# Expert layers written out, a gather ring of twelve, unit lengths inside the norm pass, and a mean summed by chunk

## The chip, the cores and the metric

The kernel runs on one core of one Trainium2 chip. The metric is the device time of one execution in microseconds, the median of several runs. The kernel before took 1501.07 us (median of three runs, 1496.75 to 1501.87).

## The reference, cut to what matters

Four images of 128 channels and 32 x 32 pixels pass through eight steps; each normalises the channels of every pixel and adds its result to x. Odd steps are expert layers, even steps are image operations. The steps that the change touches:

```
t = t + L0_ffn(ln(t))        # step 1: 8 experts, each token goes to its best 2
t = t + L1_ffn(ln(t))        # step 3: 8 gelu experts, all computed, weighted by a gate
t = t + L2_ffn(ln(t))        # step 5: 8 three-layer experts; the gate comes from mean(x, images)
x = x + L3_conv(ln_c(x))     # step 6: clusters
t = t + L3_ffn(ln(t))        # step 7: 8 experts of width 512, best 2 per token

def _ln_c(v, eps=1e-6):      # over the 128 channels of a pixel
    return (v - mean) / sqrt(var + eps)
def _L3_conv_ref(feature, ...):
    xn = l2norm(feature, axis=1)               # feature / max(|feature|, 1e-12)
    sa = softmax(conv2d(xn, conv_up_w, conv_up_b, 1), axis=1)
    ...
def _L2_ffn_ref(x, ...):
    feat = jnp.mean(x, axis=0)                 # over the four images
    w = softmax(feat @ Wr + br)
```

Everything is float32. Step 6 divides the normalised channels of a pixel by their own length; normalised and centred channels differ only by a factor per pixel, so both lengths follow from the variance.

## The kernel before

**Order of work.** x lies in SBUF as 128 channels by 4096 pixels, in 8 chunks of 512. Each engine has one queue, written out in program order step by step, and semaphores tie the queues together. Nothing plans at run time: an engine that waits holds all that is behind it in its queue.

**The norm** (`norm_pe`, `norm_act`, `norm_dve`, L252 to L282). For chunk i TensorE takes the mean off into bank i % 4 (`take_mean_off`, L226, two passes), ScalarE squares it (L241), TensorE averages the squares into bank 4 + i % 2 (`variance_pe`, L237), ScalarE takes Ln (L246) and Exp(-0.5 ..) (L250), and VectorE multiplies into `flat` (L278). TensorE's order is: chunk i + 2 centred, then the variance of chunk i. From chunk 4 on, centring waits until VectorE has read the bank of four chunks before.

**Steps 1 and 7, sparse experts.** 71 tiles of 128 token slots. GpSimd gathers the rows of a tile from HBM by an indirect DMA into a ring of `GATHER_RING` = 8 slots (L967) and scatters results by another (L972); both are issued from its one queue (`tiles_pool`):

```
for j in range(GATHER_RING):
    gather(j)
for j in range(NST):
    scatter(j)                       # waits until VectorE has written result j
    if j + GATHER_RING < NST:
        gather(j + GATHER_RING)      # waits until TensorE has read the slot's last rows
```

TensorE turns the rows (L835), multiplies into the hidden layer (L843), turns that (L851) and multiplies back (L860); VectorE writes the result (L940, L942) into a ring of 4 slots, from which the scatter reads. After the last scatter the results are read back and summed.

**Step 3** (`experts_pe`, `experts_act`, `experts_dve`). For each chunk and each of 8 experts: a product (L612), Gelu on ScalarE (L639), a product (L618), then VectorE adds a bias and scales by the gate (L656) and adds to x (L665). The gates of a chunk are spread over the partitions by DMAs from SP's queue (L574): half a buffer for even chunks, half for odd ones; a half is loaded again when its chunk's last scale is done. All four queues run this as a loop of 4 rounds of two chunks, 16 expert steps a round, and within a round the products are issued one step ahead:

```
with pe.Fori(0, NCH // 2) as c:
    for q in range(2 * E):
        hidden(c, q // E, q % E, 0)
        if q:
            result(c, q - 1)
    ...
    result(c, 2 * E - 1)
```

**Step 5** (`dense_pe`, `dense_act`, `dense_dve`): the same with three products per expert step (L1127, L1132, L1137), two Relus between them (L1146, L1151) and the same scale and add, in the same kind of loop. Its gate needs the mean of the four images: after the norm, `dense_setup_dve` (five small operations) and `dense_feat_dve` add the images as three adds of 1024 columns (L1176 to L1178) and scale (L1179); TensorE then makes the logits (L464), the gate follows, and only then the first product.

**Step 6, clusters.** After the norm a second pass over the 8 chunks finds the unit vectors: ScalarE squares `flat` (L1941), TensorE averages (L1874), VectorE bounds the result from below (L1984, `longer`), ScalarE takes Ln and Exp (L1929, L1931) and VectorE multiplies (L1994), counted by the semaphore `c6.unit`. TensorE turns each unit chunk as it comes (`rows6_pe`, L1406, 32 transposes), GpSimd copies it into a padded image (L1397), and then the 3 x 3 convolution starts (L1414).

Of the kernel before, what the change touches and what calls it, by code (L numbers as in the profile page):

```python
# [32 lines left out]
E = 8  # L33
# [22 lines left out]
GATHER_RING, SCATTER_RING, COMBINE_RING = 8, 4, 4  # L56
# [42 lines left out]
def metaformer(nc, a, out, first=0, last=8):  # L99
    ctx = ExitStack()  # L100
    with ctx:
# [474 lines left out]
        def gates_sync(sp, m):  # L576
# [17 lines left out]
            with sp.Fori(1, NCH // 2) as c:  # L594
                for u in range(2):

                    sp.wait_ge(gate_scaled, c * (2 * E) + (m.q0 + CREDIT - (1 - u) * E))
                    gates_load(sp, m, u, bass.ds(c * (2 * CH) + u * CH, CH))

        def experts_pe(pe, m):
            M = m.M
            norm_done(pe, m.s)

            def hidden(c, u, e, n):
                g = ((u * E) + e) * M + n
                h0, hn = m.hidden[n]

                pe.wait_ge(hid_ready, c * (2 * E * M) + (m.g0 + g + 1))  # L610
                at = bass.ds(c * (2 * CH) + u * CH, CH)
                nc.tensor.matmul(ps[g % BANKS][0:hn, :], m.w1[:, e, h0:h0 + hn], flat[:, at], start=True, stop=True).then_inc(hidden_ready, 1)  # L612

            def result(c, q):
                pe.wait_ge(gate_scaled, c * (2 * E) + (m.q0 + q + 1))
                for n, (h0, hn) in enumerate(m.hidden):
                    pe.wait_ge(hid_ready, c * (2 * E * M) + (m.g0 + q * M + n + 1 + BANKS))
                    mm = nc.tensor.matmul(ps[6 + q % 2][:], m.w2[0:hn, q % E, n, :], hid[0:hn, q % 2, n, :], start=n == 0, stop=n == M - 1)  # L618
                mm.then_inc(y_ready, 1)

            with pe.Fori(0, NCH // 2) as c:
                for q in range(2 * E):
                    hidden(c, q // E, q % E, 0)
                    if q:
                        result(c, q - 1)
                    for n in range(1, M):
                        hidden(c, q // E, q % E, n)
                result(c, 2 * E - 1)

        def experts_act(act, m):  # L630
            M = m.M
            with act.Fori(0, NCH // 2) as c:
                for q in range(2 * E):
                    for n, (h0, hn) in enumerate(m.hidden):
                        g = q * M + n
                        act.wait_ge(hidden_ready, c * (2 * E * M) + (m.g0 + g + 1))
                        if n == 0:
                            act.wait_ge(gate_scaled, c * (2 * E) + (m.q0 + q + 1))
                        nc.scalar.activation(hid[0:hn, q % 2, n], ps[g % BANKS][0:hn, :], ACT.Gelu, bias=m.b1[:, q % E, n:n + 1]).then_inc(hid_ready, 1)  # L639

        def scale_dve(dve, m, c, q):

            for n, (half, lo, hi) in enumerate(GATE_PARTS):
                if (half, lo) == (q // E, q % E):
                    if m.kind == "dense":
                        dve.wait_ge(gates_in[n], m.gates_in0 + 16)
                    else:
                        dve.wait_ge(gates_in[n], c * 16 + (m.gates_in0 + 16))
            dve.wait_ge(y_ready, c * (2 * E) + (m.q0 + q + 1))
            dve.wait_ge(added[m.s], c * (2 * E) + (q + 1))  # L650
            u, e = q // E, q % E
            b2 = m.bo if m.kind == "dense" else m.b2
            if b2 is None:
                ins = nc.vector.tensor_tensor(scaled[:, q % 2], ps[6 + q % 2][:], gate_bc[:, u, e, :], ALU.mult)
            else:
                ins = nc.vector.scalar_tensor_tensor(scaled[:, q % 2], ps[6 + q % 2][:], b2[:, e:e + 1], gate_bc[:, u, e, :], ALU.add, ALU.mult)  # L656
            ins.then_inc(gate_scaled, 1)

        def add_dve(dve, m, c, q):

            dve.wait_ge(gate_scaled, c * (2 * E) + (m.q0 + q + 1 + CREDIT))
            if q % E:
                dve.wait_ge(added[m.s], c * (2 * E) + (q + CREDIT))
            xi = xT[:, bass.ds(c * (2 * CH) + (q // E) * CH, CH)]
            nc.vector.tensor_tensor(xi, xi, scaled[:, q % 2], ALU.add).then_inc(added[m.s], 1)  # L665

        def experts_dve(dve, m):
            M = m.M
            with dve.Fori(0, NCH // 2) as c:
                for q in range(2 * E):  # L670
                    if q:
                        scale_dve(dve, m, c, q - 1)
                        if q >= 2:
                            add_dve(dve, m, c, q - 2)
                scale_dve(dve, m, c, 2 * E - 1)
                add_dve(dve, m, c, 2 * E - 2)
                add_dve(dve, m, c, 2 * E - 1)
# [442 lines left out]
        def dense_pe(pe, m):  # L1120
            norm_done(pe, m.s)
            with pe.Fori(0, NCH // 2) as c:
                for q in range(2 * E + 2):
                    if q < 2 * E:
                        u, e = q // E, q % E
                        pe.wait_ge(hid_ready, c * (2 * E) + (m.g0 + q + 1 + BANKS - CREDIT))
                        nc.tensor.matmul(ps[q % 2][:], m.w[0][:, e, :], flat[:, bass.ds(c * (2 * CH) + u * CH, CH)], start=True, stop=True).then_inc(hidden_ready, 1)  # L1127
                    if 1 <= q <= 2 * E:
                        r = q - 1
                        pe.wait_ge(hid_ready, c * (2 * E) + (m.g0 + r + 1 + BANKS))  # L1130
                        pe.wait_ge(m.act2, c * (2 * E) + (r + 1))
                        nc.tensor.matmul(ps[2 + r % 2][:], m.w[1][:, r % E, :], hid[:, r % 2, 0, :], start=True, stop=True).then_inc(m.hidden2, 1)  # L1132
                    if q >= 2:
                        r = q - 2
                        pe.wait_ge(m.act2, c * (2 * E) + (r + 1 + CREDIT))
                        pe.wait_ge(gate_scaled, c * (2 * E) + (m.q0 + r + 1))
# [1301 lines left out]
```

## Time and profile before

| what | us |
|---|---|
| median of three runs | 1501.07 (1496.75 to 1501.87) |
| the profiled execution | 1504.58 |
| its span, first to last instruction | 1502.8 |
| mean granted clock of TensorE | 0.868 of full speed |
| busy: TensorE / VectorE / ScalarE / GpSimd | 78% / 54% / 48% / 40% of the span |
| chain that ended last, by engine | PE 42%, POOL 20%, DVE 13%, issue 11%, DMA 7%, ACT 6% |

Times in the rows further down are microseconds from the start of the span. In the profile PE is TensorE, PEld its weight loads, DVE VectorE, ACT ScalarE, POOL GpSimd, SPq the queue of SP. The sparse stages lie at about 468 to 657 and 1284 to 1475, step 3 at 738 to 862, step 5's norm and layer at 933 to 1137, and step 6 from 1133 on.

### The profile page before, as it was taken

The page shows a single profiled execution, that of the slowest core. Times are in us where ns is not written, and L with a number is a line of the kernel's source. Part 1 is how long each engine was busy: PE and PEld are TensorE (multiplying, and loading weights), DVE is VectorE, ACT ScalarE, POOL GpSimd, SP SyncE. Part 2 cuts the span into 40 slices and gives each one's busy share as a digit, 9 for nine tenths or more (in the row PEclk, how much of TensorE's full clock was granted, in tenths as well). Part 3 has the DMA queues.
Part 4 walks back from the last instruction along what each step waited for, and adds up shares of the span by engine and source line. Part 5 has one row for each costly group of instructions (what it writes and reads, how often), then busy time and mean ns, then how long its engine had stood idle before and what let it go on. Part 6 is the DMA issues. An engine that isn't in the chain of part 4 may idle for free.

```text
span 1502.8 us, 19722 instructions
## 1 busy us (share of the span) xinstructions
PE 1178.3 (78%) x5315; PEld 725.0 (48%) x5315; DVE 817.1 (54%) x1961; ACT 724.0 (48%) x1548; POOL 595.8 (40%) x605
## 2 busy tenths in 40 slices
PE   7475767664676999967599978699997786899994
PEld 2354545544455766643334445344442345566663
DVE  2897687777766333336567735355454337433333
ACT  5444433433355444437334466555657355454543
POOL 4777777777303777750000001000000000577773
PEclk9687778766587999989799999799998896799996
DMA  7778778769310111146575500210001101111115
GB/s 209 228 229 272 233 251 270 224 204 308 116 56 24 50 52 49 50 115 181 141 173 144 87 1 1 70 43 0 0 0 70 57 1 56 36 49 51 52 51 173
DMA packets 118058, 164.48 MB, mean 109 GB/s; under 512 B 23764, under 2 KB 81256, under 8 KB 117485
## 3 DMA queue, kind: packets, MB, share of 16 engines
q0 software_dynamic: 32128, 93.24, 20.1%
q1 hardware_dynamic: 85551, 69.60, 17.0%
q8 instruction: 45, 0.74, 0.2%
q10 hardware_dynamic: 288, 0.52, 0.1%
q14 instruction: 46, 0.38, 0.1%
HBM read 143.68 MB, written 20.54 MB: 109 GB/s over the span
## 4 chain that ended last, share of the span: by engine, by line
PE 42%; POOL 20%; DVE 13%; issue 11%; DMA 7%; ACT 6%; SPq 0%; DVEq 0%; ACTq 0%; POOLq 0%
POOL arena L2360 12%; POOL arena L967 4%; PE bank L1127 4%; PE bank L843 4%; PE bank L1137 4%; DMA arena<-x_rows,sparse_index 3%; PE bank L1132 3%; PE bank L860 3%; PE bank L618 3%; POOL y_rows L972 3%; PE bank L612 3%; DVE spare L2091 3%; PE bank L226 3%; PE bank L237 2%; PE bank L851 2%
## 5 line engine op out<-in xcount | busy, mean ns | idle before, releaser
L2360 POOL DMA_INDIRECT arena<-quad_table,index x256 | 251.6, 983 | 88.0 <-issue 74.3
L2091 DVE SCALAR_TENSOR_TENSOR spare<-arena,corner,spare 128x128 f32<-128x128 f32 x768 | 225.8, 348 | 75.6 <-ACT spare L1645 68.6
L967 POOL DMA_INDIRECT arena<-x_rows,sparse_index x142 | 137.8, 971 | 225.4 <-DVE sparse_index L823 182.7
L843 PE MATMUL bank<-wbig,arena 128*128 x426 | 170.2, 509 | 0.0
L972 POOL DMA_INDIRECT y_rows<-scaled,sparse_index x142 | 143.5, 1011 | 58.1 <-issue 39.3
L1541 PE MATMUL bank<-hid,deform_w 128*128 128x128 f32 x558 | 114.7, 391 | 43.4 <-ACT hid L1655 43.4
L1645 ACT ACTIVATE spare<-arena,corner 128x128 f32<-128x128 f32 x256 | 85.1, 394 | 106.4 <-DMA arena<-quad_table,index 82.4
L860 PE MATMUL bank<-wbig,hid 128*128 (+1 forms) x994 | 134.5, 275 | 0.0
L1541 PEld LDWEIGHTS bank<-hid,deform_w 128*128 128x128 f32 x558 | 107.1, 296 | 53.6 <-ACT hid L1655 53.6
L1535 PE MATMUL bank<-ident,spare 128*128 128x128 f32 x279 | 57.0, 336 | 94.0 <-DVE spare L2091 93.8
L860 PEld LDWEIGHTS bank<-wbig,hid 128*128 128x128 f32 (+1 forms) x994 | 122.1, 192 | 0.4 <-issue 0.2
L1183 POOL MEMSET xpad<- 128x4624 f32 x1 | 4.0, 3951 | 253.9 <-DVE xT L1855 253.9
L1397 POOL COPY xpad<-hid 128x512 f32<-128x512 f32 x8 | 4.9, 617 | 230.7 <-DVE hid L1994 230.7
L656 DVE SCALAR_TENSOR_TENSOR scaled<-bank,moe_bo,arena 128x512 f32<-128x512 f32 x64 | 48.0, 750 | 85.7 <-PE bank L1137 85.6
L1535 PEld LDWEIGHTS bank<-ident,spare 128*128 128x128 f32 x279 | 36.7, 168 | 115.7 <-DVE spare L2091 85.8
L926 DVE TENSOR_TENSOR hid<-silu,bank 128x341 f32<-128x341 f32 x71 | 36.3, 511 | 98.5 <-ACT silu L895 97.2
L665 DVE TENSOR_TENSOR xT<-xT,scaled 128x512 f32 x128 | 87.2, 681 | 0.6
L900 ACT ACTIVATE hid<-silu 128x512 f32<-128x512 f32 x71 | 44.7, 630 | 88.0 <-DVE silu L931 88.0
L906 ACT COPY hid<-bank 128x384 f32<-128x384 f32 (+1 forms) x142 | 74.3, 523 | 22.9 <-PE bank L851 22.3
L1146 ACT ACTIVATE hid<-bank,moe_bias,moe_scale 128x512 f32<-128x512 f32 x64 | 49.8, 777 | 63.0 <-PE bank L1127 62.7
L843 PEld LDWEIGHTS bank<-wbig,arena 128*128 128x128 f32 x426 | 71.3, 194 | 15.5 <-issue 1.9
L851 PE MATMUL bank<-ident,hid 128*128 128x128 f32 x497 | 78.2, 274 | 0.8 <-ACT hid L906 0.7
(329 smaller groups left out, 2230.6 us busy)
## 6 DMA issues: line engine op xcount, KB each, us to landing
arena<-gates_dram SPq DMA_DIRECT2D x5, 2048.0 KB, 14.4
arena<-gates_dram SPq DMA_DIRECT2D x5, 1280.0 KB, 13.1
wbig<-_L_conv_embedding_inputs SPq DMA_DIRECT2D x16, 392.0 KB, 6.7
quad_table<-rowmaj SPq DMA_DIRECT2D x16, 256.0 KB, 4.9
arena<-quad_table,index POOLq DMA_INDIRECT x256, 3.8
x_rows<-rowmaj SPq DMA_DIRECT2D x16, 256.0 KB, 2.3
xpad<-y_rows SPq DMA_DIRECT2D x16, 256.0 KB, 3.3
flat<-y_rows SPq DMA_DIRECT2D x16, 256.0 KB, 3.8
```

The costliest lines, as they stand in the source:

```text
L665: nc.vector.tensor_tensor(xi, xi, scaled[:, q % 2], ALU.add).then_inc(added[m.s], 1)
L843: mm = nc.tensor.matmul(ps[1 + 2 * part + j % 2][:, 0:wide], t_.x[:, j % 2], wbig[:, at], start=True, stop=True)
L851: mm = nc.tensor.transpose(ps[5][:, n * TILE:(n + 1) * TILE], t_.hid[:, j % 2, n * TILE:(n + 1) * TILE], ident[:])
L860: mm = nc.tensor.matmul(ps[6 + j % 2][:, 0:C], t_.hidT[0:hn, j % 2, n * TILE:(n + 1) * TILE], w2, start=n == 0, stop=n == M - 1)
L906: nc.scalar.copy(t_.hidT[:, j % 2, 0:M * TILE], ps[5][:, 0:M * TILE]).then_inc(t_.turned_sb.sem, 1)
L967: nc.gpsimd.indirect_dma_start(out=t_.xin[:, j % GATHER_RING], out_offset=None, in_=m.x_rows, in_offset=row).then_inc(t_.gathered[j % GATH ...
L972: nc.gpsimd.indirect_dma_start(out=m.y_rows, out_offset=row, in_=t_.y[:, j % SCATTER_RING], in_offset=None, bounds_check=2 * N - 1, oob_is ...
L1535: mm = nc.tensor.transpose(ps[TR[k // 4]][:, (k % 4) * TILE:(k % 4 + 1) * TILE], d.sample[:, u, k, :], ident[:])
L1541: mm = nc.tensor.matmul(ps[YB][:, 0:TILE], d.w[:, k, :], d.sampleT[:, u, k, :], start=k == 0, stop=k == TAPS - 1)
L1645: ins = nc.scalar.activation(d.sample[:, u, k, :], quads(u, k)[:, 0:C], ACT.Copy, scale=d.corner[:, 0, at:at + 1])
L2091: ins = nc.vector.scalar_tensor_tensor(dst, src, w, dst, ALU.mult, ALU.add)
L2360: nc.gpsimd.indirect_dma_start(out=quads(u, k), out_offset=None, in_=d.table[t // IT], in_offset=row).then_inc(d.gathered[u][k // 3], 16)
```

## The change

- `GATHER_RING` goes from 8 to 12 (for both sparse steps).
- Steps 3 and 5 lose their loops on all queues: 64 expert steps in a row, with waits on constants. The order within the row is the one that the loop had inside a round, now without an end at each round: TensorE's next product is issued before the last result of the former chunk. SP's gate loads wait for the same counts as before.
- Step 5's mean is summed by chunk between the norm's multiplications: six adds of 512 columns and a scale. `dense_setup_dve` moves behind it.
- Step 6's norm and its pass over lengths become one pass. The variance bank is read twice: by ScalarE's Ln for the norm and then by VectorE's bound for the length (which waits for that Ln); the unit chunk is the centred chunk times its own reciprocal length. The bank of a centred chunk is free only when both products have read it, the variance bank only when both readers have. TensorE's transposes now start when all eight unit chunks are there. The second squares, their averages and their bound are gone.
- Some semaphores of the attention step are shared with earlier ones (its waits and counts are the same).

The diff, cut to its core:

```diff
-GATHER_RING, SCATTER_RING, COMBINE_RING = 8, 4, 4
+GATHER_RING, SCATTER_RING, COMBINE_RING = 12, 4, 4
@@ take_mean_off
             if i >= 4:
                 pe.wait_ge(normed, ln_count[s] + CREDIT + i - 3)
+                if s == 6:
+                    pe.wait_ge(c6.unit, i - 3)
@@ variance_pe
             if i >= 2:
                 pe.wait_ge(log_ready, base + i - 1)
+                if s == 6:
+                    pe.wait_ge(c6.len_in, i - 1)
@@ gates_sync
-            with sp.Fori(1, NCH // 2) as c:
-                for u in range(2):
-                    sp.wait_ge(gate_scaled, c * (2 * E) + (m.q0 + CREDIT - (1 - u) * E))
-                    gates_load(sp, m, u, bass.ds(c * (2 * CH) + u * CH, CH))
+            for i in range(2, NCH):
+                sp.wait_ge(gate_scaled, m.q0 + CREDIT + (i - 1) * E)
+                gates_load(sp, m, i % 2, slice(i * CH, (i + 1) * CH))
@@ experts_pe (experts_act, experts_dve, dense_pe, dense_act, dense_dve alike)
-            with pe.Fori(0, NCH // 2) as c:
-                for q in range(2 * E):
-                    hidden(c, q // E, q % E, 0)
-                    if q:
-                        result(c, q - 1)
-                    for n in range(1, M):
-                        hidden(c, q // E, q % E, n)
-                result(c, 2 * E - 1)
+            for q in range(NCH * E):
+                hidden(q)
+                if q:
+                    result(q - 1)
+            result(NCH * E - 1)
@@ dense_feat_dve becomes norm5_dve
-            step(nc.vector.tensor_tensor(m.feat, img[0], img[1], ALU.add))
-            step(nc.vector.tensor_tensor(m.feat, m.feat, img[2], ALU.add))
-            step(nc.vector.tensor_tensor(m.feat, m.feat, img[3], ALU.add))
+            def feat_add(i):
+                part = m.feat[:, (i % CPB) * CH:(i % CPB + 1) * CH]
+                norm_done(dve, 5, i)
+                step(nc.vector.tensor_tensor(part, chunk(flat, i - CPB) if i < 2 * CPB else part, chunk(flat, i), ALU.add))
+            for i in range(NCH):
+                norm_mult(dve, 5, i)
+                if i > CPB:
+                    feat_add(i - 1)
+            feat_add(NCH - 1)
             nc.vector.tensor_scalar(m.feat, m.feat, 1.0 / B, None, ALU.mult).then_inc(m.feat_ready, 1)
@@ new: norm6_act, norm6_dve (the passes over lengths in vlad_pe, vlad_act and vlad_dve are gone)
+            nc.scalar.preload_act_table_set(LN_EXP)
+            act.wait_ge(c6.ones, 1)
+            square_act(act, 6, 0)
+            square_act(act, 6, 1)
+            for i in range(NCH):
+                log_act(act, 6, i)
+                length_log(i)            # waits c6.len_in, i + 1
+                exp_act(act, 6, i)
+                if i + 2 < NCH:
+                    square_act(act, 6, i + 2)
+                length_exp(i)
...
+            def longer(i):
+                dve.wait_ge(log_ready, ln_count[6] + i + 1)
+                if i >= 2:
+                    dve.wait_ge(c6.unit, i - 1)
+                nc.vector.tensor_scalar(silu[:, i % 2], ps[4 + i % 2][:], 1e-24 * 1e-6 / C, None, ALU.max).then_inc(c6.len_in, 1)
+            for i in range(NCH):
+                longer(i)
+                if i:
+                    norm_mult(dve, 6, i - 1)
+                    dve.wait_ge(c6.len_ready, i)
+                    nc.vector.tensor_tensor(chunk(v6.compact, i - 1), ps[(i - 1) % 4][:], silu[:, (i - 1) % 2], ALU.mult).then_inc(c6.unit, 1)
@@ vlad_pe
             norm_done(pe, 6)
+            pe.wait_ge(c6.unit, NCH)
```

## Rows read from the trace of the kernel before

**Rows 1.** The page, costliest groups: count, busy us, mean ns, idle before and its releaser.

```profile
L967 POOL DMA_INDIRECT arena<-x_rows,sparse_index x142 | 137.8, 971 | 225.4 <-DVE sparse_index L823 182.7
L972 POOL DMA_INDIRECT y_rows<-scaled,sparse_index x142 | 143.5, 1011 | 58.1 <-issue 39.3
```

**Rows 2.** Timeline of POOL, step 1: start, length, operation, [idle before, releaser].

```profile
481.13 1.01 POOL L972 DMA_INDIRECT y_rows<-scaled,sparse_index  x1 [3.58 <-DVE scaled L940]
...
652.24 0.98 POOL L972 DMA_INDIRECT y_rows<-scaled,sparse_index  x1 [1.17 <-DVE scaled L940]
...
656.99 0.98 POOL L972 DMA_INDIRECT y_rows<-scaled,sparse_index  x1 [0.31 <-issue]
```

**Rows 3.** Timeline of POOL, step 7: first scatter, last gather, last scatter.

```profile
1297.67 1.01 POOL L972 DMA_INDIRECT y_rows<-scaled,sparse_index  x1 [4.15 <-DVE scaled L942]
...
1459.86 0.98 POOL L967 DMA_INDIRECT arena<-x_rows,sparse_index  x1 [0.30 <-issue]
...
1474.82 0.98 POOL L972 DMA_INDIRECT y_rows<-scaled,sparse_index  x1 [0.30 <-issue]
```

**Rows 4.** Timeline of DVE, step 3: ten scales apart, then the last scales of two rounds.

```profile
785.78 0.75 DVE L656 SCALAR_TENSOR_TENSOR scaled<-bank,moe_b,arena 128x512 f32<-128x512 f32 x1 [0.32 <-PE bank L618]
...
802.95 0.75 DVE L656 SCALAR_TENSOR_TENSOR scaled<-bank,moe_b,arena 128x512 f32<-128x512 f32 x1 [0.37 <-PE bank L618]
...
804.40 0.75 DVE L656 SCALAR_TENSOR_TENSOR scaled<-bank,moe_b,arena 128x512 f32<-128x512 f32 x1
...
832.46 0.75 DVE L656 SCALAR_TENSOR_TENSOR scaled<-bank,moe_b,arena 128x512 f32<-128x512 f32 x1
```

**Rows 5.** DMA issues of step 3: count, KB each, median us from issue to landing.

```profile
arena<-gates_dram SPq DMA_DIRECT2D x4, 2048.0 KB, 14.2
```

**Rows 6.** Timeline of DVE, step 5: last scale of round 1, eleven steps, last of round 2.

```profile
1008.55 0.75 DVE L656 SCALAR_TENSOR_TENSOR scaled<-bank,moe_bo,arena 128x512 f32<-128x512 f32 x1
...
1019.10 0.75 DVE L656 SCALAR_TENSOR_TENSOR scaled<-bank,moe_bo,arena 128x512 f32<-128x512 f32 x1 [1.23 <-PE bank L1137]
...
1047.42 0.75 DVE L656 SCALAR_TENSOR_TENSOR scaled<-bank,moe_bo,arena 128x512 f32<-128x512 f32 x1 [1.23 <-PE bank L1137]
...
1050.53 0.75 DVE L656 SCALAR_TENSOR_TENSOR scaled<-bank,moe_bo,arena 128x512 f32<-128x512 f32 x1
```

**Rows 7.** Timeline of DVE, end of step 5's norm and the scale of the mean.

```profile
951.39 0.69 DVE L278 TENSOR_TENSOR flat<-bank,rstd 128x512 f32<-128x512 f32 x1 [0.55 <-ACT rstd L250]
...
957.86 0.69 DVE L1179 TENSOR_SCALAR rowmaj<-rowmaj 128x1024 f32<-128x1024 f32 x1
```

**Rows 8.** Timeline of step 6, all engines: norm, lengths, transposes, convolution.

```profile
1135.15 1.41 DVE L665 TENSOR_TENSOR xT<-xT,scaled 128x512 f32 x2
...
1137.65 0.69 ACT L246 ACTIVATE rstd<-bank,eps 128x512 f32<-128x512 f32 x1 [1.12 <-PE bank L237]
...
1139.38 0.69 DVE L278 TENSOR_TENSOR flat<-bank,rstd 128x512 f32<-128x512 f32 x1 [2.82 <-ACT rstd L250]
...
1142.21 0.69 ACT L246 ACTIVATE rstd<-bank,eps 128x512 f32<-128x512 f32 x1 [1.15 <-PE bank L237]
...
1171.02 5.06 PE L1406 MATMUL bank<-ident,hid 128*128 128x128 f32 x32
...
1173.40 0.69 DVE L1994 TENSOR_TENSOR hid<-flat,rstd 128x512 f32<-128x512 f32 x1 [0.85 <-ACT rstd L1931]
...
1176.01 15.66 PE L1414 MATMUL bank<-xpad,conv_w 128*32 128x512 f32 x144
```

**Rows 9.** Busy time by stretch of step 6; after the engines PEclk, the granted clock.

```profile
1142.00:1147.00 5.00, 4.12 (x11) 1.56 (x11) 1.38 (x2) 3.62 (x7) 0.00 (x0) 1.00 0.52 213
1151.00:1154.30 3.30, 0.00 (x0) 0.02 (x1) 1.51 (x11) 2.38 (x5) 0.00 (x0) 0.78 0.00 0
1154.30:1159.00 4.70, 3.75 (x4) 1.16 (x4) 1.59 (x3) 2.23 (x5) 0.00 (x0) 0.50 0.00 0
1164.00:1169.00 5.00, 3.24 (x6) 0.76 (x6) 2.98 (x6) 4.76 (x9) 1.85 (x3) 1.00 0.00 0
```

More of the change, by code:

```diff
@@ L641, in scale_dve, with hidden, result @@
-        def scale_dve(dve, m, c, q):
+            def hidden(q):
+                pe.wait_ge(hid_ready, m.g0 + q + 1)
+                nc.tensor.matmul(ps[q % BANKS][:], m.w1[:, q % E, :], chunk(flat, q // E), start=True, stop=True).then_inc(hidden_ready, 1)
+            def result(q):
+                pe.wait_ge(gate_scaled, m.q0 + q + 1)
+                pe.wait_ge(hid_ready, m.g0 + q + 1 + BANKS)
+                nc.tensor.matmul(ps[6 + q % 2][:], m.w2[:, q % E, 0, :], hid[:, q % 2, 0, :], start=True, stop=True).then_inc(y_ready, 1)
@@ L662, in add_dve @@
             if q % E:
-                dve.wait_ge(added[m.s], c * (2 * E) + (q + CREDIT))
-            xi = xT[:, bass.ds(c * (2 * CH) + (q // E) * CH, CH)]
+                dve.wait_ge(added[m.s], q + CREDIT)
+            xi = chunk(xT, q // E)
             nc.vector.tensor_tensor(xi, xi, scaled[:, q % 2], ALU.add).then_inc(added[m.s], 1)
         def experts_dve(dve, m):
[L668 to L677, printed above, removed]
+            for q in range(NCH * E):
+                scale_dve(dve, m, q)
+                if q:
+                    add_dve(dve, m, q - 1)
@@ L1121, in dense_pe @@
             norm_done(pe, m.s)
[L1122 to L1136, printed above, removed]
-                        nc.tensor.matmul(ps[6 + r % 2][:], m.w[2][:, r % E, :], hid[:, r % 2, 1, :], start=True, stop=True).then_inc(y_ready, 1)
@@ new lines, in dense_pe @@
+            for q in range(NCH * E + 2):
+                if q < NCH * E:
+                    pe.wait_ge(hid_ready, m.g0 + q + 1 + BANKS - CREDIT)
+                    nc.tensor.matmul(ps[q % 2][:], m.w[0][:, q % E, :], chunk(flat, q // E), start=True, stop=True).then_inc(hidden_ready, 1)
+                if 1 <= q <= NCH * E:
+                    r = q - 1
+                    pe.wait_ge(hid_ready, m.g0 + r + 1 + BANKS)
+                    pe.wait_ge(m.act2, r + 1)
+                    nc.tensor.matmul(ps[2 + r % 2][:], m.w[1][:, r % E, :], hid[:, r % 2, 0, :], start=True, stop=True).then_inc(m.hidden2, 1)
+                if q >= 2:
+                    r = q - 2
+                    pe.wait_ge(m.act2, r + 1 + CREDIT)
+                    pe.wait_ge(gate_scaled, m.q0 + r + 1)
+                    nc.tensor.matmul(ps[6 + r % 2][:], m.w[2][:, r % E, :], hid[:, r % 2, 1, :], start=True, stop=True).then_inc(y_ready, 1)
@@ L1161, in dense_setup_dve @@
+        def dense_dve(dve, m):
+            for q in range(NCH * E):
+                scale_dve(dve, m, q)
+                if q:
+                    add_dve(dve, m, q - 1)
+            add_dve(dve, m, NCH * E - 1)
         def dense_setup_dve(dve, m, step):
@@ new lines, in norm6_dve @@
+        def norm6_dve(dve):
+            loaded(dve, "vlad")
+            for i in range(NCH):
+                nc.vector.memset(c6.rows[i][:, :, C:C + 1], 1.0)
+            nc.vector.memset(c6.raised[:], 0.5 * float(np.log(RAISE))).then_inc(c6.ones, 1)
+            def longer(i):
[3 more added lines that the diff above has]
+                nc.vector.tensor_scalar(silu[:, i % 2], ps[4 + i % 2][:], 1e-24 * 1e-6 / C, None, ALU.max).then_inc(c6.len_in, 1)
+            for i in range(NCH):
+                longer(i)
[3 more added lines that the diff above has]
+                    nc.vector.tensor_tensor(chunk(v6.compact, i - 1), ps[(i - 1) % 4][:], silu[:, (i - 1) % 2], ALU.mult).then_inc(c6.unit, 1)
+            norm_mult(dve, 6, NCH - 1)
+            dve.wait_ge(c6.len_ready, NCH)
+            nc.vector.tensor_tensor(chunk(v6.compact, NCH - 1), ps[(NCH - 1) % 4][:], silu[:, (NCH - 1) % 2], ALU.mult).then_inc(c6.unit, 1)
@@ L1867, in vlad_pe @@
         def vlad_pe(pe):
             loaded(pe, "vlad")
-            for i in range(NCH):
-                pe.wait_ge(c6.sq_done, i + 1)
-                if i >= 2:
-                    pe.wait_ge(c6.len_in, i - 1)
-                nc.tensor.matmul(ps[4 + i % 2][:], mean[:], squares[:, i % 2], start=True, stop=True).then_inc(c6.ss, 1)
             norm_done(pe, 6)
+            pe.wait_ge(c6.unit, NCH)
             for i in range(NCH):
```

154 lines of the change are left out of this document (54 added, 100 removed).

## The prediction, written before the run

> **What bounds the kernel now.** I read the page's costliest groups first, then the timelines of POOL, of DVE and of step 6, then busy time by stretch. No engine bounds the whole; the change touches four places with four limits, so each is read in its own stage.
>
> In the sparse steps GpSimd's queue is the limit. A scatter takes 1.01 us, a gather 0.97 [rows 1], each with an issue gap of 0.30 to 0.31 [rows 2, 3]: 2.6 us a tile. TensorE is quicker: where scatters wait for results alone, one follows the other after 1.17 + 0.98 = 2.15 us [rows 2]. Between the gaps POOL has no slack but at its ends. Its idle time in front of the 142 scatters is 58.1 us [rows 1]; 142 x 0.30 = 42.6 of it is issue, and 15.5 us are real waits. At the starts, 3.58 and 4.15 us stand before the first scatters [rows 2, 3], 7.1 beyond issue. That leaves 8.4 us, and the tails hold them: the last 8 scatters of step 7 take from 1460.84 (end of the last gather) to 1475.80, 14.96 us, where 8 x 1.29 = 10.3 would do.
>
> In steps 3 and 5 the cadence of DVE's scale shows the limit: ten steps of step 3 in 17.17 us, 1.717 each [rows 4]; eleven of step 5 in 28.32, 2.575 each [rows 6]. A round of 16 should take 27.47 and 41.19; from end of round to end of round it takes 28.06 and 41.98. So a boundary costs 0.59 and 0.79.
>
> In step 5's front the gate waits for the mean, ready at 957.86 + 0.69 = 958.55, 6.47 us after the norm's last product ended (951.39 + 0.69) [rows 7]. In step 6 two passes follow one another, from the last add (1136.56) to the last unit chunk (1174.09), and the convolution starts at 1176.01 [rows 8].
>
> **The ring, -14.0.** Nothing is added; four gathers of each sparse step move ahead of the first scatter. They take 4 x (0.97 + 0.30) = 5.1 us where POOL idled 3.3 and 3.9 beyond issue. The first scatter is 1.2 to 1.8 us late by that, which costs nothing, since POOL is then busy throughout and the same gathers are gone from its later queue: 7.1 us at the two starts. At the tails 12 scatters stand behind the last gather, 12 x 1.31 = 15.7 us of POOL. TensorE can be four results ahead (the ring of results is still 4) and needs 8 x 2.15 = 17.2 us for the rest. So up to 1.5 us stays idle at each tail; I leave 0.75, half of that: 8.4 - 1.5 = 6.9. Sum 14.0. Bounds: 15.5 (no idle left); 7.1 if the tails do not gain. For the forecast's own range I take 11.0, the starts and half the tails. The transfers are the same in number and size. What is late next: TensorE at the tails.
>
> **The loops, -4.1.** Three inner boundaries each: 3 x 0.59 + 3 x 0.79 = 1.77 + 2.37 = 4.1. What goes is the drained pipeline: with one row of 64, TensorE issues the next chunk's product ahead of the last result of the old one. The cover to watch is the gate: a half buffer is free at a chunk's last scale, its load lands after 14.2 us [rows 5] and an issue, and it is wanted nine steps later, 9 x 1.717 = 15.45. Some 0.3 us of slack remain after an issue of about 0.9 (my bound: the round's own slack was that and the 0.59). If the load comes 0.4 late three times, 1.2 us go: bound -3.0. A second bound is a boundary that stays, rival D.
>
> **The mean, -4.0.** Three adds of 1024 columns go; of six of 512, four lie in DVE's waits of the norm (0.55 us before its last product [rows 7]), and may push that product by 0.4. Behind it stand two adds of 0.70 (two take 1.41 [rows 8]) and the scale, 0.69: ready at 952.08 + 0.4 + 1.40 + 0.69 = 954.57, 4.0 earlier. The setup moves behind it; all between the last product and the scale, 957.86 - 952.08 = 5.78, less three adds of 1.41, leaves 1.55 us for it. TensorE's logits hide it, as the gate waits for them and ScalarE needs the setup only for the first Relu. Without that cover the gain is 4.0 - 1.55 = 2.45. Bounds -4.5 and -2.4.
>
> **The cluster norm, +8.** Gone are eight squares, averages and the separate pass. Added: waits. The first squares now wait for the memsets behind the last add, log(0) moves from 1137.65 to about 1138.6. Then one chain per chunk, which the diff gives: log(i) on ScalarE, `longer`(i) on DVE, which stands in DVE's queue ahead of the product and the unit of chunk i - 1; these free a bank; TensorE centres chunk i + 3 into it, and the variance of i + 1 stands behind that in TensorE's queue; then log(i + 1). The four passes of 512 columns take 0.69 each [rows 8], 2.76; centre and variance take 2.14, from the end of the first product, 1140.07, to the log at 1142.21 [rows 8]. That is 4.9 us; squares and logs overlap slightly, I take 4.75, for the four chunks whose centring waits. Before, two chunks took 1142.21 - 1137.65 = 4.56. The other three intervals I put at 3.6, 3.6 and 3.1 (the same chain without the wait for the bank), and the tail at 3.95 (log, `longer`, product, length and unit with their handovers). So the last unit chunk is done at 1138.6 + 3.6 + 4 x 4.75 + 3.6 + 3.1 + 3.95 = 1171.9, against 1174.09, if TensorE's clock holds. All 32 transposes then stand behind it, which before ran beside the pass: 28 of them fit between 1171.02 and 1174.09 [rows 8], 0.11 each, 3.5 in all. The convolution then starts at 1175.4, -0.6.
>
> But the clock does not hold in such a stretch. With TensorE busy 4.12 of 5 us it is granted 1.00; in the second pass, after 3.30 us with no matmul, 0.78 and then 0.50 (1.2 GHz); it is 1.00 again with 3.24 of 5 busy [rows 9]. In the new chain TensorE works some 1.9 us (4.12 us for 5.00 / 2.28 chunks) of each 4.75, and stands idle from the first centrings on for the memsets. At half clock its part of the four waiting chunks grows by about 1.7 each, 6.8: last unit at 1178.7, transposes 5 to 7.0, convolution at 1184 to 1185.7. I take 1184, +8. Bounds: -1.5 (full clock and shorter handovers) and +11.5 (the clock half from the first chunk to the last transpose). GpSimd's copies of the image follow the transposes as before. The value lies nearest the row at 0.50, as it has the nearest share of waits.
>
> The Trainium skill (TensorE: Matmul & The Clock Gate, section "Loop structure matters more than you think") says that the loop nest decides whether matmuls run warm, and that a wait between every two lets the array go cold. That speaks against the one-pass norm; by it the term is +8, by a row of full clock about 0, and the stretch at 0.50 after the idle one is what agrees with it here [rows 9].
>
> **Sum.** -14.0 - 4.1 - 4.0 + 8.0 = -14.1. The profiled execution took 1504.58, so 1490.5; the median of the runs shown is 3.5 lower, so **1487** as a median.
>
> **Rivals.** Against 1501.1, a difference under 0.3%, 4.5 us, can't be told from none.
>
> A. The clock stays at 2.4 GHz through the cluster norm: its term is about 0, 1490.5 - 8 - 3.5 = 1479. For it: 3.24 busy of 5 was enough for 1.00 [rows 9]. Against: 0.50 after one idle of 3.3 us. Chance 0.15.
>
> B. Only the starts gain from the ring: the tails are TensorE's by then, 2.15 a tile, and POOL's idle time moves there. Term -7.1 in place of -14.0, so 1494. Against: 12 scatters are 15.7 us of POOL's own work. Chance 0.10.
>
> C. Slower: TensorE's clock stays at 1.2 GHz through norm, transposes and the whole convolution. Price: 11.5, and 15.66 more for the 144 matmuls of the convolution [rows 8] at half speed, 27.2 against gains of 22.1: +5, 1506. It decides from a cluster loss of 26.6, 4.5 above those gains. Against: the convolution is continuous work, and the clock came back with less [rows 9]. Chance 0.05.
>
> D. The boundary isn't the loop's order: the same bubble stays at a chunk's end, and only branches go. The Trainium skill (Advanced Engine Details and Errata, "Control Flow Timing") gives a compare-and-branch as about 108 ns; six would be an estimated 0.65 us. By the rows the six boundaries are 4.1; without their gain the sum is 1490.5 + 4.1 - 3.5 = 1491. This is also how the change could fail to do what it says. Chance 0.07.
>
> **How the numbers follow.** Forecast 0.63, with its own range from 1482 (-15.5 - 4.5 - 4.5 + 5) to 1496 (-11 - 3 - 2.4 + 11.5). A and the forecast's lower end give 1477 as low; 1496 as high holds B and D. Faster by over 0.3% is under 1496.6: the forecast but for 0.03, A, half of B and most of D, 0.85. Same 0.10, slower 0.05 (C).
>
> **What would show it.** Ring: 12 gathers in a row, no idle before the first scatter but issue, tail gaps under 1 us; POOL's real waits 15.5 down to about 1.5. Loops: the scales run at 1.717 and 2.575 across every 16 steps. Mean: ready about 2.5 us after the last product. Cluster: logs 4.75 apart at 1.00 or about 6.5 at 0.50, transposes only behind the last unit, convolution about 8 later after the step's start. I am wrong if the logs come every 2.3 us, if the clock is 1.00 there, or if POOL still waits before its scatters.

## The result, and the profile after

The changed kernel took 1491.18 us (median of eight runs, 1488.72 to 1497.18) against 1501.52 for the kernel before beside it: a ratio of 0.9938, 95% interval 0.9919 to 0.9957. That is faster by 10.3 us, inside the range and 4.2 us above the predicted 1487. The profiled execution took 1491.38, its span is 1489.4 us.

Where the 13.4 us between the two profiled spans lie, stage by stage (starts and ends from the timelines; "other" is the rest, stretches in which none of the four changes lies):

| stretch | before | after | difference | forecast |
|---|---|---|---|---|
| step 1, first gather to end of last scatter | 190.10 | 184.78 | -5.32 | -14.0 |
| step 7, the same | 192.06 | 187.81 | -4.25 | with step 1 |
| step 3, first to last scale | 115.96 | 114.12 | -1.84 | -4.1 |
| step 5, first to last scale | 162.49 | 160.18 | -2.31 | with step 3 |
| step 5, first norm product to first scale | 33.90 | 28.77 | -5.13 | -4.0 |
| step 6, last add to first product of the convolution | 39.45 | 46.88 | +7.43 | +8.0 |
| other | | | -2.0 | 0 |

The rest of -2.0 is made of larger moves both ways: -2.6 us up to step 1's first gather, +1.6 from step 1 to step 3, -3.1 from the convolution to step 7, +2.0 at the end. What these are is taken up with the eighth experiment.

**The ring.** POOL's timeline of the changed kernel, step 1's first scatter and step 7's tail (start, length, operation, [idle before, releaser]); they answer to [rows 2, 3]:

```profile
479.03 0.94 POOL L944 DMA_INDIRECT arena<-x_rows,sparse_index  x1 [0.30 <-issue]
480.28 1.02 POOL L949 DMA_INDIRECT y_rows<-scaled,sparse_index  x1 [0.30 <-issue]
...
1439.47 0.97 POOL L944 DMA_INDIRECT arena<-x_rows,sparse_index  x1 [0.30 <-PE bank L812]
...
1447.24 0.98 POOL L949 DMA_INDIRECT y_rows<-scaled,sparse_index  x1 [0.30 <-issue]
1449.10 0.98 POOL L949 DMA_INDIRECT y_rows<-scaled,sparse_index  x1 [0.88 <-DVE scaled L919]
1451.40 0.98 POOL L949 DMA_INDIRECT y_rows<-scaled,sparse_index  x1 [1.32 <-DVE scaled L919]
...
1458.11 0.98 POOL L949 DMA_INDIRECT y_rows<-scaled,sparse_index  x1 [1.22 <-DVE scaled L919]
1459.39 0.98 POOL L949 DMA_INDIRECT y_rows<-scaled,sparse_index  x1 [0.30 <-issue]
```

The start is as foreseen: nothing but issue stands before the first scatter. The tail is not. From the end of the last gather, 1440.44, to the end of the last scatter, 1460.37, it takes 19.93 us, where 12 scatters are 15.7 us of POOL's work; five of them again wait for VectorE's result. The page of the changed kernel has the same for all scatters, against [rows 1]:

```profile
L949 POOL DMA_INDIRECT y_rows<-scaled,sparse_index x142 | 143.3, 1009 | 49.0 <-issue 38.4
```

Less 142 x 0.30 of issue, POOL's real waits are 6.4 us, where 15.5 had been and about 1.5 was foreseen. The reason stands in VectorE's groups of costliest lines (count, busy us, mean ns, idle before by releaser). The changed kernel's copies of results:

```profile
L919 DVE TENSOR_TENSOR scaled<-bank,spare 128x128 f32<-128x128 f32 x71 | 20.7, 292 | 80.9 <-PE bank L837 49.2 <-DMA y_rows<-scaled,sparse_index 31.5 <-issue 0.2
L917 DVE COPY scaled<-bank 128x128 f32<-128x128 f32 x71 | 20.7, 291 | 97.2 <-DMA y_rows<-scaled,sparse_index 91.5 <-PE bank L837 4.2
```

VectorE now waits 31.5 us in step 7 (L919) and 91.5 in step 1 (L917) until an earlier scatter has landed and its slot is free. In the kernel before, the same line of step 7 (L942) waited 74.0 us, all of it for TensorE. From the first scatter to the last gather TensorE's first product of a tile had waited 10.9 and 7.8 us for gathered rows in the two steps; in the changed kernel no such wait is left there. So the ring of gathers no longer holds TensorE; the ring of four results does.

**The loops.** VectorE's timeline of the changed kernel, scales 32 steps into each layer and 16 later, and one neighbour; they answer to [rows 4, 6]:

```profile
797.69 0.75 DVE L639 SCALAR_TENSOR_TENSOR scaled<-bank,moe_b,arena 128x512 f32<-128x512 f32 x1 [0.37 <-PE bank L613]
...
799.47 0.75 DVE L639 SCALAR_TENSOR_TENSOR scaled<-bank,moe_b,arena 128x512 f32<-128x512 f32 x1 [0.42 <-PE bank L613]
...
825.16 0.75 DVE L639 SCALAR_TENSOR_TENSOR scaled<-bank,moe_b,arena 128x512 f32<-128x512 f32 x1 [0.37 <-PE bank L613]
...
1038.50 0.75 DVE L639 SCALAR_TENSOR_TENSOR scaled<-bank,moe_bo,arena 128x512 f32<-128x512 f32 x1 [1.23 <-PE bank L1112]
...
1079.70 0.75 DVE L639 SCALAR_TENSOR_TENSOR scaled<-bank,moe_bo,arena 128x512 f32<-128x512 f32 x1 [1.23 <-PE bank L1112]
```

Sixteen steps now take 27.47 and 41.20 us across what was a boundary, which is 16 times the cadence inside a round.

**The mean.** In VectorE's timeline of the changed kernel the last product of step 5's norm, and the scale of the mean, against [rows 7]:

```profile
943.51 0.69 DVE L282 TENSOR_TENSOR flat<-bank,rstd 128x512 f32<-128x512 f32 x1
...
945.56 0.69 DVE L1159 TENSOR_SCALAR rowmaj<-rowmaj 128x1024 f32<-128x1024 f32 x1
```

The mean is ready 946.25 - 944.20 = 2.05 us after the last product, where it was 6.47; the adds push that product by 0.24.

**The cluster norm.** All engines of step 6 in the changed kernel, and busy time by stretch (after the engines the granted clock), against [rows 8, 9]. A row that runs past the end of the stretch shown is cut off there, as the convolution's is:

```profile
1119.59 1.48 DVE L647 TENSOR_TENSOR xT<-xT,scaled 128x512 f32<-128x512 f32 x2
...
1123.05 0.69 ACT L250 ACTIVATE rstd<-bank,eps 128x512 f32<-128x512 f32 x1 [0.73 <-PE bank L241]
...
1133.17 0.69 ACT L250 ACTIVATE rstd<-bank,eps 128x512 f32<-128x512 f32 x1 [2.85 <-PE bank L241]
...
1139.40 0.69 ACT L250 ACTIVATE rstd<-bank,eps 128x512 f32<-128x512 f32 x1 [2.55 <-PE bank L241]
...
1161.60 0.69 DVE L1892 TENSOR_TENSOR hid<-bank,silu 128x512 f32<-128x512 f32 x1
...
1162.55 5.47 PE L1387 MATMUL bank<-ident,hid 128*128 128x128 f32 x32 [6.60 <-DVE hid L1892]
...
1167.95 12.64 PE L1395 MATMUL bank<-xpad,conv_w 128*32 128x512 f32 x113
```

```profile
1129.00:1152.00 23.00, 14.25 (x17) 4.86 (x18) 5.89 (x10) 10.40 (x19) 2.46 (x4) 0.65 0.01 5
1152.00:1162.50 10.50, 2.16 (x4) 0.30 (x2) 6.96 (x11) 7.30 (x13) 1.99 (x4) 0.66 0.00 0
1162.50:1168.00 5.50, 5.45 (x36) 5.32 (x40) 0.91 (x1) 3.52 (x7) 0.47 (x1) 0.66 0.00 0
```

The logs of chunks 2 and 3 stand 6.23 us apart, each waiting 2.55 to 2.85 for TensorE, at a granted clock of 0.65 in the mean, so most of the stretch at 1.2 GHz and the rest at 2.4. The last unit ends at 1162.29, and all 32 transposes stand behind it. So the two parts of the loss are alike: the last unit comes 41.2 us after the last add, where it was 37.5, and the convolution 5.7 us after the last unit, where it was 1.9.

The size holds to about a microsecond only. In four executions with the old stage (the kernel before twice, and two of the kernels below) the convolution starts 38.41 to 40.23 us after the last add; in three with the one-pass norm as changed it is 46.88, 47.47 and 48.54.

### The profile page after: what moved, and what is told of

It reads as the page before. It is cut to its first block, busy times and chain, and to the rows that moved or that the text cites. A ratio compares the mean times of both kernels' runs of the same rounds, so it can differ in the third digit from the quotient of the medians.

```text
span 1489.4 us, 19115 instructions
## 1 busy us (share of the span) xinstructions
PE 1162.3 (78%) x5299; PEld 723.1 (49%) x5299; DVE 808.7 (54%) x1964; ACT 715.0 (48%) x1537; POOL 594.8 (40%) x605
## 4 chain that ended last, share of the span: by engine, by line
PE 47%; DVE 15%; POOL 14%; issue 10%; DMA 7%; ACT 6%; SPq 0%; DVEq 0%; ACTq 0%; POOLq 0%
POOL arena L2346 9%; PE bank L820 6%; PE bank L837 4%; DVE spare L2072 4%; PE bank L1102 4%; PE bank L1107 4%; PE bank L1112 4%; PE bank L613 4%; PE bank L608 3%; POOL arena L944 3%; PE bank L228 3%; PE bank L241 3%; PE bank L828 2%; DMA y_rows<-scaled,sparse_index 2%; DMA quad<-quad_table,index 2%
## 5 line engine op out<-in xcount | busy, mean ns | idle before, releaser
L228 PE MATMUL bank<-xT,centre 128*128 128x512 f32 x112 | 66.9, 702 | 32.1 <-DVE hid L1889 13.0
L647 DVE TENSOR_TENSOR xT<-xT,scaled 128x512 f32<-128x512 f32 x128 | 87.2, 681 | 0.2
L625 ACT ACTIVATE hid<-bank,moe_b 128x512 f32<-128x512 f32 x64 | 44.0, 687 | 73.0 <-PE bank L608 57.6
L820 PEld LDWEIGHTS bank<-wbig,arena 128*128 128x128 f32 x426 | 71.3, 194 | 15.5 <-issue 1.9
```

What stands on the lines that cost most here:

```text
L820: mm = nc.tensor.matmul(ps[1 + 2 * part + j % 2][:, 0:wide], t_.x[:, j % 2], wbig[:, at], start=True, stop=True)
```

## The experiments

Times are medians where rounds were run; stretches come from the profiled execution of each kernel. The first four were timed beside 1503.54 us for the kernel before, the next three beside 1501.71; the changed kernel's 1491.18 is from the first measurement, where it gained 10.3 on the kernel before. The last two kernels were executed once each. Set against the kernel before of its own batch, each of the second to seventh kernel gains more than the changed one: by 5.2, 9.1, 7.6, 7.6, 2.5 and 23.4 us in their order here.

**The ring of twelve alone**, in the kernel before (with the shared semaphores that make room for four more):

```diff
-GATHER_RING, SCATTER_RING, COMBINE_RING = 8, 4, 4
+GATHER_RING, SCATTER_RING, COMBINE_RING = 12, 4, 4
```

> The kernel before with the gather ring of twelve alone. Theory (TensorE sets the tail of step 7): the first gather to the last scatter's end of step 1 goes from 190.1 to about 184.8 us and of step 7 from 192.1 to about 187.8; together 9.6 us below the kernel before. Rival (the sum of the forecast, POOL sets both tails): 14.0 less, step 7 at 184. Rival (only the starts gain): 7.1 less.

Measured: 1494.94 against 1503.54 (ratio 0.9944, 0.9927 to 0.9961), 8.6 us. Steps 1 and 7 took 184.24 and 187.52, together 10.4 less. The theory holds; the forecast's 14 does not, and neither does a gain at the starts alone. Split at the end of the last gather, and with 4 x 1.31 = 5.24 us for the four scatters that the longer ring moves behind it: the starts gained 176.62 + 177.10 - 2 x 5.24 - 167.95 - 167.85 = 7.4 us, the tails 13.48 + 14.96 + 2 x 5.24 - 16.29 - 19.67 = 3.0, nearly all of it in step 1.

**Six result slots**, in the changed kernel (two semaphores that nothing uses any more make room):

```diff
-GATHER_RING, SCATTER_RING, COMBINE_RING = 12, 4, 4
+GATHER_RING, SCATTER_RING, COMBINE_RING = 12, 6, 4
```

> The changed kernel with six result slots in place of four, and nothing else. Theory: TensorE is only some three tiles ahead of the scatters because a slot is free only when its scatter has landed; with two slots more it is five ahead, the last 12 scatters of step 7 go back to back, and from the last gather's end to the last scatter's end it takes about 16 us instead of 19.9; about 4 us less in step 7, 1 in step 1. Rival: TensorE needs 2.25 us a tile whatever the slots, and is never held by them: no change, 19.9.

Measured: 1487.96. POOL's timeline of that kernel, step 7's tail:

```profile
1440.19 0.97 POOL L944 DMA_INDIRECT arena<-x_rows,sparse_index  x1 [0.30 <-DVE scaled L919]
...
1449.26 0.98 POOL L949 DMA_INDIRECT y_rows<-scaled,sparse_index  x1 [0.30 <-issue]
...
1454.58 0.98 POOL L949 DMA_INDIRECT y_rows<-scaled,sparse_index  x1 [0.47 <-issue]
1455.87 0.98 POOL L949 DMA_INDIRECT y_rows<-scaled,sparse_index  x1 [0.30 <-issue]
```

From 1441.16 to 1456.85 it is 15.69 us, no gap above 0.47: twelve scatters back to back. Step 7 took 183.71 in place of 187.81, step 1 183.55 in place of 184.78. In VectorE's timelines seven results of step 7 are written after the end of the last gather, where the changed kernel writes nine. This was the missing part: four slots held TensorE back, so that too few results were ready when the gathers ended.

**The old cluster stage** in the changed kernel, its functions as before and ring, loops and mean as changed:

```diff
-                if s == 6:
-                    norm6_dve(dve)
-                elif s == 5:
+                if s == 5:
                     norm5_dve(dve, layer[5], step)
...
```

> The changed kernel with the cluster stage of before (norm, then the pass over lengths); ring, loops and mean as changed. Theory (the one-pass norm costs 7.4 us): from the last add to the first product of step 6's convolution 39.5 us instead of 46.9, the whole about 7.4 below the changed kernel. Rival (the stage's own loss is given back behind it, as the stretch from the convolution to step 7's first gather was 3.1 us shorter in the changed kernel's trace): the whole only 4 below.

Measured: 1484.11 (ratio 0.9865, 0.9846 to 0.9884), 7.1 below the changed kernel. The convolution starts 38.41 us after the last add. The one-pass norm costs about what its own stage shows, and the rival's 4 us for the whole does not come. The 3.1 us behind the stage that the rival starts from are in this trace too (107.73 to step 7's first gather, 104.61 in the changed kernel); the eighth experiment has the unchanged kernel at 106.19, so they can't all be put down to the stage.

**Extra products** that nobody reads, to keep TensorE busy in the one-pass norm:

```diff
                 variance_pe(pe, s, i)
+                if s == 6:
+                    for _ in range(2):
+                        nc.tensor.matmul(ps[6][:], centre[:], chunk(xT, i), start=True, stop=True)
```

> The changed kernel with two extra products of 512 columns after each variance of step 6, into a bank that nobody reads; the result is the same. Theory (half of the clock costs the stage its 7 us): the granted clock is 1.00 in the stage, the logs of chunks 2 to 5 stand 4.8 apart instead of 6.3, and the convolution starts 40 to 41 us after the last add instead of 46.9; the whole 6 us less. Rival (the chain's waits alone cost it): the logs stay over 6 us apart, and the extra products make it later.

Measured: 1485.64, 5.5 less than the changed kernel. ScalarE's timeline and busy time by stretch of that kernel:

```profile
1131.79 0.69 ACT L250 ACTIVATE rstd<-bank,eps 128x512 f32<-128x512 f32 x1 [1.06 <-PE bank L241]
1136.54 0.69 ACT L250 ACTIVATE rstd<-bank,eps 128x512 f32<-128x512 f32 x1 [1.06 <-PE bank L241]
1141.28 0.69 ACT L250 ACTIVATE rstd<-bank,eps 128x512 f32<-128x512 f32 x1 [1.06 <-PE bank L241]
```

```profile
1129.00:1150.00 21.00, 16.98 (x38) 7.10 (x39) 8.20 (x14) 13.73 (x25) 3.08 (x5) 1.00 0.03 12
```

At a clock of 1.00 the logs are 4.75 apart, the forecast's figure for full clock, and the convolution starts 40.67 us after the last add. More work made the stage 6.2 us shorter. The chain itself is then no longer than the old one: the last unit ends at 1156.62, 35.1 us after the last add, where it was 37.5. What stays above the old stage's 39.45, 1.2 us, comes from the transposes behind it, with 5.5 us from the last unit to the convolution in place of 1.9; and 1.2 is less than the old stage differs by itself.

**VectorE's order turned**:

```diff
             for i in range(NCH):
                 longer(i)
-                if i:
-                    norm_mult(dve, 6, i - 1)
-                    dve.wait_ge(c6.len_ready, i)
-                    nc.vector.tensor_tensor(chunk(v6.compact, i - 1), ps[(i - 1) % 4][:], silu[:, (i - 1) % 2], ALU.mult).then_inc(c6.unit, 1)
+                norm_mult(dve, 6, i)
+                dve.wait_ge(c6.len_ready, i + 1)
+                nc.vector.tensor_tensor(chunk(v6.compact, i), ps[i % 4][:], silu[:, i % 2], ALU.mult).then_inc(c6.unit, 1)
...
```

> The changed kernel with VectorE's order in step 6 turned: the bound of chunk i stands behind the product and the unit of chunk i - 1, not ahead of them. Theory (the order makes one chain per chunk, log, bound, product, unit, centre, variance): the units no longer wait for the next log, ScalarE's own 3.75 us a chunk or half of an 8.4 us chain over two chunks is the limit, logs 3.8 to 4.2 apart instead of 6.3, convolution 38 to 41 us after the last add instead of 46.9. Rival (only the clock matters): the logs stay over 4.7 apart, over 6 at half clock.

Measured: 1483.74 (1479.83 to 1489.45). ScalarE's logs and busy time by stretch:

```profile
1137.69 0.67 ACT L250 ACTIVATE rstd<-bank,eps 128x512 f32<-128x512 f32 x1
1141.28 0.68 ACT L250 ACTIVATE rstd<-bank,eps 128x512 f32<-128x512 f32 x1
1144.88 0.68 ACT L250 ACTIVATE rstd<-bank,eps 128x512 f32<-128x512 f32 x1
```

```profile
1140.00:1150.00 10.00, 5.64 (x12) 1.65 (x10) 5.95 (x9) 7.67 (x15) 1.86 (x3) 1.00 0.00 0
1153.90:1164.20 10.30, 4.82 (x23) 4.85 (x24) 4.12 (x6) 6.35 (x12) 1.24 (x2) 0.50 0.00 0
```

The logs are 3.60 apart and follow ScalarE's own work without idle time; the convolution starts after 36.82 us. The bound had stood in VectorE's queue ahead of the unit that frees a bank, and so tied every bank to the next log. With it behind, the clock is 1.00 up to 25 us after the last add with no extra product, and then 0.50 for 10 us, over the last chunks and most of the transposes. In the mean of the stage it is 0.86, against 0.71 in the changed kernel and 0.83 in the kernel before. How much of the gain is the shorter chain and how much the clock, the run does not separate.

The stage is 10.1 us shorter, but this execution is only 1.9 us below the profiled one of the changed kernel (1489.45 against 1491.38): up to step 1's first gather, in unchanged code, it took 4.9 us longer.

**The transposes in the pass**, two chunks behind, with their copies on ScalarE:

```diff
                 variance_pe(pe, s, i)
+                if s == 6 and i >= 2:
+                    rows6_pe(pe, i - 2)
...
                 length_exp(i)
+                if i >= 2:
+                    rows_act(i - 2)
...
```

> The changed kernel with each chunk's transposes issued in the pass, two chunks behind, into two free banks, and their copies there too. Theory (what stands behind the last unit is 6.3 us of transposes, and TensorE idle in the pass is what lowers the clock): the convolution follows the last unit by about 2 us, 42 to 43 us after the last add if the clock stays at half and 36 to 37 if the added work lifts it. Rival (ScalarE's eight added copies of 0.59 lengthen the chain by as much): 46 or more.

Measured: 1488.86 (1485.07 to 1490.72). The convolution follows the last unit by 1.36 us and starts after 43.20, near the 42 to 43 that were expected if the clock does not rise. It did not: it was 0.68 between 1123 and 1150, and 0.68 in the changed kernel over the same stretch behind the last add (1126.7 to 1153.7). Added work does not always lift the clock.

**The best version**: six slots, the turned order, the first squares not waiting for the memsets, the square ahead of the length's log, and all transposes behind the convolution:

```diff
...
             conv6_turned_pe(pe, CPB - 1)
+            for i in range(NCH):
+                rows6_pe(pe, i)
             pe.wait_ge(v6.rows_sb, NCH)
...
```

> The changed kernel with six result slots, VectorE's order turned, the first squares not waiting for the memsets (only the first length does), the square of chunk i + 2 ahead of the length's log, and all transposes moved behind the convolution, where TensorE waited 5.2 us for the softmax. Theory: 5 us less in the sparse steps; convolution 30 to 36 us after the last add instead of 46.9, with nothing given back behind it; 1470 to 1476 in all. Rival (transposes and copies there hold the product with the image rows): the stretch from the convolution to step 7's first gather grows by 3 or more, 1475 to 1480.

Measured: 1467.96 (1465.38 to 1469.37), ratio to the kernel before 0.9772 (0.9747 to 0.9797); 23 us below the changed kernel. VectorE's and TensorE's timelines of it: the last add, the convolution's start, the transposes behind it.

```profile
1117.89 1.48 DVE L647 TENSOR_TENSOR xT<-xT,scaled 128x512 f32<-128x512 f32 x2
```

```profile
1148.36 1.94 PE L1395 MATMUL bank<-xpad,conv_w 128*32 128x512 f32 x8 [8.34 <-POOL xpad L1378]
...
1166.86 3.66 PE L1387 MATMUL bank<-ident,hid 128*128 128x128 f32 x32
```

The convolution starts 28.99 us after the last add; from there to step 7's first gather it takes 106.21, within what other kernels show. Stage and time are both better than the 30 to 36 and the 1470 to 1476 that were expected. The granted clock of the stage is 0.82 in the mean, as in the kernel before, so the 10.5 us that it is shorter than there do not come from a higher clock.

**The kernel before again**, unchanged, for the spread of what was not touched.

> The kernel before once more, for a second profile of it. Theory (what was not changed varies from one execution to the next, or goes with the clock): from the last scatter of step 7 to the end 27 to 29.5 us, from step 1's last scatter to step 3's first scale 86 to 89, and, as with the old cluster stage in both kernels that have it, 107.6 from the convolution to step 7's first gather. Rival (the ring of twelve makes the end longer): 27.0 again at the end, where kernels with twelve slots took 28.4 to 29.6.

Measured in this one execution: 28.47 us from the last scatter to the end in place of 27.0, and 106.19 from the convolution to step 7's first gather in place of 107.73. My 107.6 for the second stretch was three executions that happened to agree: over all those profiled it took 104.6 to 107.7, and the three had a granted clock of 0.80 in it where all others had 0.82 to 0.86. The largest move of unchanged code stands at the front: up to step 1's first gather it is 464.4 to 470.2 us. At the end the kernels with twelve slots took 28.3 to 29.5, so most of what looked like a longer end is the spread of an unchanged kernel; whether the longer ring adds up to 1 us there stays open. The "other" row of the table above is of the size of this spread.

**The written-out loops drained** every 16 steps, as the rounds were:

```diff
             for q in range(NCH * E):
                 hidden(q)
-                if q:
+                if q % (2 * E):
                     result(q - 1)
-            result(NCH * E - 1)
+                if q % (2 * E) == 2 * E - 1:
+                    result(q)
...
```

> The changed kernel with steps 3 and 5 still written out, but the work issued as the loop's rounds had it: the last result and the last add of 16 steps ahead of the next 16's first product. Theory (what went is the drained pipeline): step 5's last three rounds take 41.2 us plus 0.7 to 0.8 each again, from first to last scale 162.4 instead of 160.2; step 3, from the end of its first 16 steps, up to 84.0 instead of 82.1. Rival (the branches and the table loads at the loop's head): 160.2 to 160.6 and 82.1 to 82.5.

Measured: 1495.40 in all; step 5 from first to last scale 161.85, between the theory's 162.4 and the rival's 160.6; step 3 from the end of its first 16 steps 83.90 (84.18 in the kernel before, 82.13 in the changed one). VectorE's timeline of it, the end of step 5's second round:

```profile
1037.45 0.75 DVE L640 SCALAR_TENSOR_TENSOR scaled<-bank,moe_bo,arena 128x512 f32<-128x512 f32 x1
...
1042.56 0.75 DVE L640 SCALAR_TENSOR_TENSOR scaled<-bank,moe_bo,arena 128x512 f32<-128x512 f32 x1 [2.96 <-PE bank L1115]
```

Sixteen steps take 27.97 and 41.76: the drain is 0.50 of the 0.59 us in step 3 and 0.56 of the 0.79 in step 5. Together 3 x (0.50 + 0.56) = 3.2 of the 4.1; the rest, 0.9, went with the loops themselves. What in them took it (branches, or in step 3 the table load of Gelu at each round's head, of which four became one) was not told apart.

## Why the prediction was right in sign and 4 us too low

- **The ring, the step that failed.** "TensorE can be four results ahead", and with it 6.9 us from the tails. The starts gave what was said: 7.1 forecast, 7.4 measured in both kernels with twelve slots. The tails gave 2.2 (1.9 and 0.3) in the changed kernel: a term mis-sized by 4.7, about the whole miss of 4.2. The prediction's own sign of being wrong, that POOL still waits before its scatters, came with it: 6.4 us of real waits. Two things were wrong. A slot of the result ring is not free when its scatter is issued but when it has landed, 2.3 us later in the median of the trace's DMA issues; with the scatter's place in the queue that left TensorE three tiles ahead, not four: of the twelve results behind the last gather nine were still to be written. And the last two scatters come after TensorE's last result, so TensorE's 17.2 us and POOL's 15.7 do not simply overlap: in step 7 the last eight of the nine follow one another in 2.15 us each, from 1440.84 to 1458.06, and two scatters stood behind. Six slots removed both, 5.3 us together. Rival B (1494), in which the tails gain nothing, was nearly true of step 7, and for the whole it came nearer than the forecast. (The 11.0 in the forecast's range is not quite its own sum: the starts and half the tails are 10.6 by the 6.9 taken, 11.3 by the 8.4 there.)

The Trainium skill (DMA: Bandwidth & Descriptors, in its part on the two cost components of a DMA) puts most of a fixed cost of some 2.0 us into the receipt of the write, before which the semaphore does not fire. The trace's 2.3 us for a scatter, from issue to landing, is of that size; how it divides into its parts, no run here shows.

- **The loops.** 4.1 forecast, 4.15 measured. The cause was mostly the drain, as said. Rival D falls; the loops' own share is 0.9. The gates came in time at every former boundary.
- **The mean.** 4.0 forecast; the mean itself came 4.18 earlier after the first product, and 5.13 at the first scale. Six of the eight kernels with the new mean, all but the changed kernel and the one with six slots, show 29.3 to 29.7 us for that stretch, 4.2 to 4.6 below 33.9, so most of the last microsecond belongs to that execution.
- **The cluster norm.** +8 forecast, +7.43 measured, and by the mechanism that was named: logs 5.9 to 6.5 apart where centring waits (6.5 foreseen), the transposes behind the last unit, and a clock below full, though at 0.65 in the mean and not at half throughout. The extra products show that the lowered clock was worth 6.2 us. The turned order points to why it fell early in the pass: with the chain through VectorE's queue untied, it held up to 25 us after the last add. Rival A (the clock holds, about 0 for the stage) was false for the change, though its price was near: +1.2 once the clock was held. The row that it was argued from, 3.24 of 5 us busy at 1.00, says less than it seems: in the same trace the clock is at 0.50 again from 1169.9 us, 0.9 us behind that stretch. Rival C did not come: the convolution itself ran at 1.00, as before.
- The rule of the Trainium skill on TensorE's clock (TensorE: Matmul & The Clock Gate, "Loop structure matters more than you think") spoke against the one-pass norm: a loop nest with a long wait between matmuls lets the array go cold. By it the term came out, with 0.65 granted between 1129 and 1152. The waits here are for VectorE and not, as in the page's example, for a DMA; turning the order of VectorE's queue made the stage 10.1 us shorter.

So the sum of the measured terms is -9.6 - 4.15 - 5.1 + 7.4 = -11.4, near the 10.3 of the medians; all terms but the ring's tails stood within 1.2 us of the forecast. That the profiled pair differs by 13.4, almost the forecast's 14.1, is luck: 2.0 of it lies in unchanged stretches.

## What to carry to other kernels

A ring that is made longer moves the limit to the next ring in the line: count when its slots come free by the landing of the transfer, and size both together (eight to twelve here wanted more than four beside it; six was the one size tried). A pass that is merged to save instructions can cost more than it saves if an early instruction in a shared queue waits for the next stage's result; put what frees a buffer ahead of what starts the next chunk. At an end, count what is left behind the last result separately from what overlaps it.

## What the runs showed of the hardware

- Two products per chunk that nobody reads made step 6's front 6.2 us shorter, by holding the granted clock at 1.00 in place of 0.65; useful transposes in the same place, with their copies on ScalarE, left it at 0.68. With the turned order and no added work at all it was 1.00 up to 25 us after the last add, and 0.50 for the next 10.
- Unchanged stretches differ between executions by as much as a term of this sum: the start to step 1's first gather 464.4 to 470.2, the convolution to step 7's first gather 104.6 to 107.7, the end 27.0 to 29.5, step 1's last scatter to step 3's first scale 85.5 to 89.0. A change of one or two microseconds can be read only inside its own stage.
